# Three graph aggregations and two dense layers in one scope

### Which function is being tuned?

```python
# L0: twice
h = x @ W
msg = h[src] * norm[:, None]                 # norm = dinv[src] * dinv[dst]
z = relu(segment_sum(msg, dst) + b)
...
x = layernorm(x + L0(x))
# L1
msg = h[edge_src] + relvectors[edge_rel]
red = segment_sum(msg, edge_dst)             # then a GRU cell
...
# L2: edge attention over edge_attr; L3: one more graph convolution
```

### What does the change do?

The five scopes become one, `layers`. The chunks are 512 columns wide (the last two 384 and 256), so that each holds whole node tiles. A chunk's evicted sums stay on chip in `staged` and are the stationary operand of the dense layer, which TensorE runs after the fifth node tile of the following chunk. VectorE finishes the layer's rows and, with ScalarE, writes their f16 parts at once into columns of the matrix that are no longer needed: those of chunk 0 in the second pass, those of chunk 1 in the third. Both are brought back from the copy in DRAM, and the order of the chunks is changed to leave time for that. The scale for the second pass comes from a bound instead of a peak. Attribute pieces for the split are 416 columns, with two load buffers, up to five per chunk. The file's last layer still uses the old functions.

```diff
--- before.py
+++ after.py
@@ -50,8 +50,8 @@
 LN_EPS = 1e-5
 PEAK_COLS = 832
 PEAK_PIECES = EDGES_P // 2 // PEAK_COLS
-SPLIT_COLS = 832
-SPLIT_PIECES = 16
+SPLIT_COLS = 416
+SPLIT_PIECES = EDGES_P // 2 // SPLIT_COLS
...
+CHAIN_TILES = (4, 4, 4, 4, 4, 3, 2)
+CHAIN_FIRST = tuple(sum(CHAIN_TILES[:c]) for c in range(len(CHAIN_TILES)))
+CHAIN_ORDERS = ((0, 1, 2, 3, 4, 5, 6), (1, 0, 2, 3, 4, 5, 6), (0, 2, 1, 3, 4, 5, 6))
+CHAIN_WIDTH = 4 * P
+PEAKS_AT = (6, 6, 6, 6, 4, 4, 0)
+SPLITS_AT = (5, 5, 5, 5, 5, 4, 3)
...
+def layers(nc, io, keep):
+
+    CHUNKS_IN = len(CHAIN_TILES)
+    PASSES = len(CHAIN_ORDERS)
+    STEPS = [(p, c) for p in range(PASSES) for c in CHAIN_ORDERS[p]]
+    TURN = 4
...
+        held = sc.sb("held", [P, NODE_TILES, D])
+        staged = sc.sb("staged", [P, HALF, CHAIN_WIDTH])
...
+        sums = sc.ps("sums", [P, 2, HALF, CHAIN_WIDTH])
+        turned = sc.ps("turned", [P, 4, 512])
...
+        adj = keep["adj"]
+        spare = held[:, :, :].bitcast(F16)
...
+        def made(g):
+
+            return sum(CHAIN_TILES[c] for _, c in STEPS[:g])
+
+        def made_at(p, t):
+
+            order = [s for c in CHAIN_ORDERS[p] for s in tiles_of(c)]
+            return NODE_TILES * (p + 1) + order.index(t) + 1
+
+        def matrix(p, c, s):
+
+            if p > 0 and c == 0:
+                return spare[:, s, 0:width(c)]
+            if p == 2 and c == 1:
+                return adj[:, s, 0:width(c)]
+            return adj[:, s, columns(c)]
+
+        def parts(p, s):
+
+            return spare[:, s, :] if p == 0 else adj[:, s, (p - 1) * CHAIN_WIDTH:p * CHAIN_WIDTH]
...
+            def load_piece(n):
+                sp.dma_start(attr_raw[:, n % 2, :], io["attr_t"][:, n * SPLIT_COLS:(n + 1) * SPLIT_COLS]).then_inc(
+                    split_in[n % 2], 16)
+
+            def split_pieces(p, j):
+                for n in range(split_before(p, j), split_before(p, j) + SPLITS_AT[j]):
+                    sp.wait_ge(rest, n + 1)
+                    sp.sem_inc(tick, 1)
+                    if n + 2 < SPLIT_PIECES:
+                        load_piece(n + 2)
+                    for half in range(2):
+                        at = half * (EDGES_P // 2) + n * SPLIT_COLS
+                        sp.dma_start(
+                            io["attr_parts"].rearrange("(a f) e -> f a e", a=2)[:, :, at:at + SPLIT_COLS],
+                            attr_parts[half * ATTR:(half + 1) * ATTR, n % 2, :, :]).then_inc(split_stored[n % 2], 16)
+
+            def save(c):
+                sp.dma_start(io["adj_copy"][:, :, columns(c)], adj[:, :, columns(c)]).then_inc(saved, 16)
...
+            save(0)
+            for c in range(1, CHUNKS_IN):
+                sp.wait_ge(saved, 16 * c)
+                sp.sem_inc(tick, 1)
+                save(c)
+            sp.wait_ge(saved, 16 * CHUNKS_IN)
+            sp.sem_inc(tick, 1)
+
+            sp.wait_ge(summed, CHUNKS_IN)
+            sp.sem_inc(tick, 1)
+            sp.dma_start(spare[:, :, :], io["adj_copy"][:, :, columns(0)]).then_inc(back0, 16)
+            sp.wait_ge(attr_scaled, 1)
+            sp.sem_inc(tick, 1)
+            load_piece(0)
+            load_piece(1)
+            for j in range(CHUNKS_IN):
+                split_pieces(1, j)
+
+            sp.wait_ge(multiplied, NODE_TILES)
+            sp.sem_inc(tick, 1)
+            sp.dma_start(vectors, io["relvectors"]).then_inc(vec_in, 16)
+            for j, c in enumerate(CHAIN_ORDERS[2]):
+                g = 2 * CHUNKS_IN + j
+                sp.wait_ge(summed, g)
+                sp.sem_inc(tick, 1)
+                if j == 0:
+                    sp.dma_start(adj[:, :, 0:CHAIN_WIDTH], io["adj_copy"][:, :, columns(1)]).then_inc(back1, 16)
+                sp.dma_start(counts[:, 0:width(c)], io["rel_counts"][:, columns(c)]).then_inc(rel_in, 16)
+                for h, out in enumerate((out0, out1)):
+                    sp.wait_ge(out, g + 1)
+                    sp.sem_inc(tick, 1)
+                    sp.dma_start(io["agg_t"][h, :, columns(c)], staged[:, h, 0:width(c)]).then_inc(sum_stored[h], 16)
+                split_pieces(2, j)
...
+            for piece in range(PEAK_PIECES):
+                if piece >= 2:
+                    pool.wait_ge(attr_seen, piece - 1)
+                    pool.sem_inc(tick, 1)
+                pool.dma_start(keep["attr_slots"][:, piece % 2, :],
+                               io["attr_t"][:, piece * PEAK_COLS:(piece + 1) * PEAK_COLS]).then_inc(
+                                   peak_in[piece % 2], 16)
...
+        @block.tensor
+        def _(pe):
+            def turn(g):
+
+                p, c = STEPS[g]
+                pe.wait_ge(out0, g + 1)
+                pe.sem_inc(tick, 1)
+                pe.wait_ge(out1, g + 1)
+                pe.sem_inc(tick, 1)
+                if made(g):
+                    pe.wait_ge(activated, made(g))
+                    pe.sem_inc(tick, 1)
+                for k in range(CHAIN_TILES[c]):
+                    for h in range(HALF):
+                        last = nc.tensor.matmul(turned[:, k, 0:D], staged[:, h, k * P:(k + 1) * P], w[p][:, h, :],
+                                                start=(h == 0), stop=(h == HALF - 1))
+                    last.then_inc(multiplied, 1)
+
+            pe.wait_ge(consts, 64)
+            pe.sem_inc(tick, 1)
+            for g, (p, c) in enumerate(STEPS):
+                j = g % CHUNKS_IN
+                if g >= 2:
+                    pe.wait_ge(out0, g - 1)
+                    pe.sem_inc(tick, 1)
+                    pe.wait_ge(out1, g - 1)
+                    pe.sem_inc(tick, 1)
+                if p > 0 and c == 0:
+                    pe.wait_ge(back0, 16)
+                    pe.sem_inc(tick, 1)
+                if p == 2:
+                    pe.wait_ge(looped, loops_done(c))
+                    pe.sem_inc(tick, 1)
+                for s in range(NODE_TILES):
+                    if j == 0:
+                        pe.wait_ge(low_done, s + 1 if p == 0 else made_at(p - 1, s))
+                        pe.sem_inc(tick, 1)
+                    for h in range(HALF):
+                        for part in range(2):
+                            last = nc.tensor.matmul(
+                                sums[:, g % 2, h, 0:width(c)],
+                                parts(p, s)[:, part * D + h * P:part * D + (h + 1) * P], matrix(p, c, s),
+                                start=(s == 0 and part == 0),
+                                stop=(s == NODE_TILES - 1 and part == 1 and p < 2))
+                    if s == TURN and 0 < g <= 2 * CHUNKS_IN:
+                        turn(g - 1)
...
+        @block.scalar
+        def _(act):
+            def round_tile(p, t, temp):
+                nc.scalar.activation(parts(p, t)[:, 0:D], temp, ACT.Identity,
+                                     scale=NORMED_SCALE if p == 2 else 1.0).then_inc(high_done, 1)
...
+                act.wait_ge(summed, g + 1)
+                nc.scalar.activation(staged[:, 0, 0:width(c)], sums[:, g % 2, 0, 0:width(c)], ACT.Identity,
+                                     scale=shrink(p)).then_inc(out0, 1)
+                if p < 2:
+                    if j == 0:
+                        act.wait_ge(saved, 16 * CHUNKS_IN if p else 16)
+                        act.sem_inc(tick, 1)
+                    for k, t in enumerate(tiles_of(c)):
+                        act.wait_ge((activated, normed)[p], made(g) - p * NODE_TILES + k + 1)
+                        act.sem_inc(tick, 1)
+                        round_tile(p + 1, t, y[:, k, :])
+                if p:
+                    for n in range(split_before(p, j), split_before(p, j) + SPLITS_AT[j]):
+                        if n >= 2:
+                            act.wait_ge(split_stored[n % 2], 32 * (n // 2))
+                            act.sem_inc(tick, 1)
+                        act.wait_ge(split_in[n % 2], 16 * (n // 2) + 16)
+                        act.sem_inc(tick, 1)
+                        nc.scalar.activation(attr_parts[:, n % 2, 0, :], attr_raw[:, n % 2, :], ACT.Identity,
+                                             scale=keep["attr_scale"][:, 0:1]).then_inc(rounded, 1)
...
+            def peaks(j):
+                first = sum(PEAKS_AT[:j])
+                for piece in range(first, first + PEAKS_AT[j]):
+                    dve.wait_ge(peak_in[piece % 2], 16 * (piece // 2) + 16)
+                    nc.vector.tensor_reduce(keep["attr_peaks"][:, piece:piece + 1],
+                                            keep["attr_slots"][:, piece % 2, :], AX.X, ALU.max,
+                                            apply_absolute_value=True).then_inc(attr_seen, 1)
...
+            def finish(g):
+
+                p, c = STEPS[g]
+                n = made(g)
+                for k, t in enumerate(tiles_of(c)):
+                    dve.wait_ge(multiplied, n + k + 1)
+                    if p == 0:
+                        if n + k >= 4:
```

(81 more changed lines are left out.)

152 lines of the change are left out of this document (added).

### What does the profiler show before the change?

How to read it: one execution, slowest core, us unless ns; L and a number is a source line. 1 busy time by engine, 2 the same in 40 slices (tenths; PEclk the granted TensorE clock), 3 DMA queues, 4 the chain that set the end, 5 groups by cost and what they waited for, 6 DMA issues and landing times. The chain is left out here.

```text
span 2253.1 us, 45053 instructions
## 1 busy us (share of the span) xinstructions
PE 1767.2 (78%) x9499; PEld 1088.8 (48%) x9500; DVE 1335.5 (59%) x3204; ACT 835.0 (37%) x1563; POOL 597.6 (27%) x572
## 2 busy tenths in 40 slices
PE   3766665997699548979939599999799999567984
PEld 2444443554455324535515256555465655344553
DVE  9777775432611551125768588888599998563006
ACT  1055554100211021103311278777588887411000
POOL 1000000010000100000021277777677777310001
PEclk8576665998899878989979799999899999878997
DMA  2000001697544533342323378777777777575614
GB/s 87 4 1 0 0 0 33 206 294 225 157 149 130 166 101 114 115 145 68 93 75 114 118 220 225 221 228 219 196 226 225 221 220 223 177 241 178 201 57 147
DMA packets 274004, 327.73 MB, mean 145 GB/s; under 512 B 83881, under 2 KB 232251, under 8 KB 273853
## 3 DMA queue, kind: packets, MB, share of 16 engines
q1 hardware_dynamic: 230029, 174.22, 26.2%
q0 software_dynamic: 43840, 151.94, 22.3%
HBM read 251.69 MB, written 74.37 MB: 145 GB/s over the span
## 5 line engine op out<-in xcount | busy, mean ns | idle before, releaser
L1661 POOL DMA_INDIRECT edge_kv<-kv,edge_src_now x440 | 501.2, 1139 | 152.4 <-issue 126.3
L917 PE MATMUL agg_sums<-first_adj,agg_parts 128*128 x2400 | 419.8, 338 | 58.3 <-DVE agg_parts L840 58.3
L917 PEld LDWEIGHTS agg_sums<-first_adj,agg_parts 128*128 128x128 f16 x2400 | 236.5, 99 | 242.9 <-issue 79.0
L1739 ACT ACTIVATE edge_d_kv<-edge_ps_d,third_d_scale 128x512 f32<-128x512 f32 x440 | 264.7, 681 | 9.1 <-PE edge_ps_d L1679 9.0
L1711 PE MATMUL edge_ps_m<-edge_message,edge_hot 128*128 128x256 f32 x880 | 221.6, 396 | 6.2
L641 ACT ACTIVATE first_adj<-build_part 128x1200 f32 x136 | 159.3, 1171 | 119.5 <-PE build_part L674 96.9
L1823 DVE SCALAR_TENSOR_TENSOR edge_prod<-edge_prod,edge_d_kv 128x256 f32<-128x256 f32 x440 | 180.0, 427 | 29.6 <-ACT edge_d_kv L1739 0.9
L1677 PE MATMUL edge_ps_d<-third_w_high,edge_attr 128*128 128x512 f16 x440 | 169.6, 385 | 18.1 <-issue 10.9
L1815 DVE TENSOR_TENSOR edge_prod<-edge_ps_q,edge_kv 128x512 f32<-128x512 f32 x220 | 141.3, 684 | 59.9 <-DMA edge_kv<-kv,edge_src_now 32.4
L1711 PEld LDWEIGHTS edge_ps_m<-edge_message,edge_hot 128*128 128x128 f32 x880 | 152.1, 191 | 41.1 <-issue 1.8
L1678 PE MATMUL edge_ps_d<-third_w_low,edge_attr 128*128 128x512 f16 x440 | 169.5, 385 | 0.0
(11 more groups left out here) (316 smaller groups left out, 2503.7 us busy)
## 6 DMA issues: line engine op xcount, KB each, us to landing
adj_copy<-first_adj SPq DMA_DIRECT2D x8, 2500.0 KB, 13.9
second_adj<-adj_copy SPq DMA_DIRECT2D x6, 2500.0 KB, 10.2
edge_dst_all<-dst_place SPq DMA_DIRECT2D x110, 128.0 KB
edge_attr<-attr_parts SPq DMA_DIRECT2D x440, 32.0 KB
first_tables<-attr_t POOLq DMA_DIRECT2D x32, 416.0 KB
agg_attr_raw<-attr_t SPq DMA_DIRECT2D x32, 416.0 KB
attr_parts<-first_tables SPq DMA_DIRECT2D x64, 208.0 KB
agg_t<-agg_staged SPq DMA_DIRECT2D x64, 200.0 KB, 2.0
```

The source lines that it names most:

```text
L917: last = nc.tensor.matmul(ps[:, par, h, 0:CHUNK], parts[:, s, part, h * P:(h + 1) * P], adj[:, s, bass.ds((j * 2 + par) * CHUNK, CHUNK)], ...
L1661: nc.gpsimd.indirect_dma_start(kv[:, step, :], None, io["kv"], bass.IndirectOffsetOnAxis(ap=src_now[:, turn, step:step + 1], axis=0), boun ...
L1739: nc.scalar.activation(d_kv[:, m % 2 * G + k, :], ps_d[:, k, :], ACT.Silu, scale=d_scale[:, 0:1]).then_inc(activated, 1)
```

### How long did it take before?

| What | Value |
|---|---|
| Time before, median of 3 runs | 2253.21 us (2247.83 to 2255.19) |
| The profiled execution's own time | 2254.61 us |
| Span of the profiled execution | 2253.1 us |
| Mean granted clock of TensorE | 0.873 |
| TensorE busy (matmul) | 1767.2 us, 78% |
| VectorE busy | 1335.5 us, 59% |
| ScalarE busy | 835.0 us, 37% |
| GpSimd busy | 597.6 us, 27% |
| DMA | 327.73 MB, mean 145 GB/s |

### Did it help?

The edit saved 4.0% of the run time.

The changed kernel takes 2160.46 us (median of 4 runs, 2156.21 to 2165.62) against 2251.9 us before (median of 4, 2247.83 to 2255.19): a ratio of 0.9596 with a 95% interval of 0.9567 to 0.9625, or 91 us less. The forecast was 2151 us, with a range of 2115 to 2195 us.

A forecast was written before the change was run, and what follows sets the result against it. TensorE was taken to set the time only inside the three aggregations, with hand-overs through DRAM between; 14 + 410 + 13 + 49 + 6 + 15 + 12 = 519 us instead of 620.7, so 2253 - 102 = 2151 us, between 2115 and 2195.

The forecast's parts named there:

- hand-overs between the aggregations: Between the three aggregations: stores, loads, splitting the first tiles and draining the scales, put at 149 us of the stage's 620.7 us.
- TensorE's work: In the rewritten stage: three aggregations 410 us, relation products 13 us, two dense layers 49 us; the products stay unchanged.
- the layers: Two dense layers, 24.71 and 32.28 us of TensorE before; at the better rate 49 us for both.
- the start: Idle time of TensorE at the first aggregation's start, kept at 14 us.
- late tiles in the first chunk: First chunk of the stage: 6 us kept for tiles that come late.
- stalls: Across the chunks, 15 us of TensorE stalls, since VectorE now paces each chunk.
- the end: Behind the last chunk of the stage, 12 us kept.
- The rival: Second and third aggregation: 9 us attribute pieces grow each chunk by 20 to 35 us, near 2430 us; slower given 0.03.

### Why was the prediction right?

The main cause: everything that a dense layer needs beside TensorE (sums brought out, rows finished by VectorE, f16 parts) now happens while TensorE multiplies the next chunk; before, it happened between two aggregations, and TensorE waited for much of that time. That the chunk sums stay on chip is not what pays. Two runs show it. With the sums kept on chip but TensorE made to wait, after each layer, until its rows were finished, the kernel took 2255.47 us, 1.0027 times the time before (1.0013 to 1.0041). With every sum of the first two passes sent to DRAM and loaded back, but the attribute pieces put into the time of that trip, it took 2159.62 us, 0.96 times (0.958 to 0.962), the same as the change itself at 2160.46 us and 0.9596 times (0.9567 to 0.9625). The first of these runs also has the one scope, the wider chunks and the bound, so none of these brings the gain without the overlap.

Point by point:

- The cause was forecast as hand-overs between the aggregations that would move into the next chunk's shadow (run beside its products), worth 102 us: right in kind. The rewritten stage fell from 620.7 to 535.2 us, that is by 85.5 us, TensorE's idle time in it from 130.3 to 62.4 us. The forecast credited the removed store and load of the sums and the shadow together; the runs give the credit to the shadow. How much of the old idle time was finishing and how much loading is not divided by any run: between the aggregations, the trace of before ends 44.6 us of TensorE's waits with loads and 29.2 us with f16 parts.
- Within the changed kernel's shadow, the finishing of the rows is the large part. Moving each layer directly behind its own chunk, so that TensorE waits for the eviction (the copy of a chunk's finished sums into `staged`), cost only 11 us (2171.37 us), 1.18 us at nearly every chunk; letting TensorE wait for the finished rows as well cost 84 us more (2255.47 us). By the traces of these two, the waiting grew by 65 us (idle time 68.3 and 133.5 us) and the products, at a lower clock, by 24 us (busy time 476.8 and 500.5 us). Letting the second and third aggregation begin only when every row of the one before is finished cost about 5 us (2165.53 us), since a later wait, for relation counts, shrank by 7.8 us in return.
- TensorE's work was forecast at 472 us, for products, layers and relation products together, and measured at 472.8 us. The clock came in only through the layers: both were priced at the faster of the two stretches before (24.71 us, where the other took 32.28 us). The 149 us that were called hand-overs were in fact 130.3 us of idle time and some 18 us of layers and products at a lower clock; these 18 us went too, as the sum assumed without saying so.
- The miss is idle time: 47 us were forecast (14 for the start, 6 for late tiles in the first chunk, 15 for stalls, 12 for the end) and 62.4 us measured. The start was the term most off, 23.0 us in place of 14: it was taken over from the kernel before, but now TensorE waits for both layers' weights and biases ahead of its first product, and they are queued behind all 3200 KB of rows. With that wait moved to the first layer the first product starts with 12.9 us of idle time and the stage gains 7.6 us (2155.09 us). The late tiles cost nothing: no wait for one is seen in the first chunk, neither at this start nor at the earlier one. Stalls were 22.8 us in place of 15: 4.9 us in the first pass behind peak loads, 7.2 us at the end of the second, where the chunks shrink and VectorE's pieces do not, and 10.7 us for relation counts in the third. The end took 16.6 us in place of 12, with the last attribute pieces behind the last eviction. So the stage gave 85.5 us where 102 were forecast; that the whole kernel came within 10 us of the forecast is in part luck: of the 91 us gained, 5.5 us lie outside the stage, and the forecast had no term for them.
- The rival, that the in-order waits for evictions make each chunk grow if an attribute piece takes 9 us, was given a price of 2430 us. The mechanism is real: the run that lengthened VectorE's loop from eviction to eviction by a trip through DRAM, to 33.4 us for 25 us of products, took 2250.84 us. In the change itself the loop just fits: 25.1 us from eviction to eviction in the second pass, of which the five attribute pieces take 11.6 us. That is about 2.3 us a piece with two buffers, where 2 were forecast and the rival needed 9.

The Trainium skill, TensorE: Matmul & The Clock Gate, section "HAM oscillation — how this bites in real kernels", describes a matmul loop that waits for a transfer at every tile, falls back to the low clock in the wait and starts the next tile cold, each time anew. The runs agree, with waits for rows in the place of transfers: with 8 us of waiting before a chunk of the second pass the granted clock within the chunk was 0.89 of the full 2.4 GHz and its products took 24.4 us; with 1.2 us it was 1.00 and they took 21.7 us. The Trainium skill, DMA: Bandwidth & Descriptors, section "Rules for kernel authors", advises to issue a transfer early, compute, and wait late; the two runs through DRAM, 2250.84 us with VectorE waiting through the trip and 2159.62 us with its attribute pieces put there, agree.

Left open: the stage explains 85.5 us of the 91 us. Behind it the one profile of before is 10 us longer than the changed kernel's (1255.0 and 1244.5 us) with the same code. The profiles of the six runs that vary the changed kernel show 1243.1 to 1248.5 us there, so some 5 us are the spread of single profiles; the one profile of before lies above them all, and why is not shown. What one scope in place of five, wider chunks, and the bound in place of a peak add beside the overlap was not tried.

### What carries over to other kernels?

Where one engine's long stage alternates with another's, count the engine-to-engine loop for a chunk (eviction, transfer, product, finishing, side work) and compare it with the chunk's products: where it fitted here (25.0 us), a trip through DRAM inside it cost next to nothing; where it did not (33.4 us for 25 us of products), the excess was paid at most chunks and used up the whole gain. In an in-order queue the order of side work decides: put it where the engine would wait for the loop anyway, not between the loop's own steps. And wait for an operand at its first use, not at the top of the queue: here that started the first product 10.1 us earlier, and the stage gained 7.6 us.

### What did the runs show of the hardware?

- A trip of a chunk's sums (up to 512 KB) to DRAM and back, 14 times, did not lengthen the kernel once other work filled it: 2159.62 us with it, 2160.46 us for the change without it. TensorE still waited 16.0 us for it, while other waits shrank by about as much. (The reordering that made room for it was not run alone, so a small price of the trip could be hidden in that.)
- Pauses cost clock besides their own time. Waiting for the rows in 14 places added 65 us of idle time and, by a granted clock that fell from 0.94 to 0.89 over the stage, 24 us to products whose number did not change: over a third of the idle time again.
- A small load right behind a large one in the same queue was slow even to issue. In the changed kernel the first load of relation counts (32 KB) was issued right behind the 3200 KB restore of part of the matrix and took 5.59 us to issue, the later ones 0.53 us; it landed 11.5 us after its issue, the median was 2.0 us. TensorE's stall of 6.87 us is the wait for it. The six runs that vary the changed kernel repeat it: 5.2 to 5.5 us to issue, 11.4 to 12.0 us to land. On the queue's timeline:

```profile
749.02 0.60 SPq L1186 DMA_DIRECT2D first_adj<-adj_copy  x1
749.68 5.59 SPq L1187 DMA_DIRECT2D layers_w<-rel_counts  x1
...
779.46 0.53 SPq L1187 DMA_DIRECT2D layers_w<-rel_counts  x1
```
